# A fused attention and routed feed-forward kernel: turns written out, loop weights and small inputs issued by the synchronization engine, the first tile's reciprocal moved

## The diff under test

On the synchronization engine the six small inputs are now issued behind the stores of the first two tiles, and the ten pieces of `w_main` between the stores of later tiles; on ScalarE these issues and its wait for `s_win_in` are gone. The loop over the turns 0 to 5 is a Python loop on all five engines, so that six turns stand one after the other in each program. The reciprocal of tile 0, which stood behind the four token steps, the addition to `scale1` and the wait for the rotary rows, now stands ahead of them; the reciprocals of the later tiles stand ahead of the wait for their rotary rows and are otherwise where they were.

```diff
@@ synchronization engine
             for t in range(2):
                 store_kv(t, t)
+            sp.wait_ge(s_win_in, 48)
+            for dst, source in ((bq, "bq"), (bk, "bk")):
+                sp.dma_start(dst, a[source]).then_inc(s_weights, 16)
+            for dst, source in ((bv, "bv"), (bo, "bo"), (router, "router")):
+                sp.dma_start(dst, a[source].partition_broadcast(P)).then_inc(s_weights, 16)
+            sp.dma_start(expert_id[0:1, :], a["experts"]).then_inc(s_weights, 16)
+
+            def load_main(piece):
+                sp.dma_start(w_main[:, bass.ds(piece, 1)].rearrange("p a n -> p (a n)"),
+                             a["w_main"][bass.ds(piece, 1)].rearrange("a p n -> p (a n)")).then_inc(s_weights, 16)
             with sp.Fori(1, 4) as i:
                 two_tiles(i)
+                load_main(i * 2 - 2)
+                load_main(i * 2 - 1)
             store_kv(8, 0)
             store_q(6, 0)
+            load_main(6)
             store_kv(9, 1)
             store_q(7, 1)
+            load_main(7)
@@
             with sp.Fori(5, 7) as i:
                 two_tiles(i)
+                load_main(i + 3)
@@
-            with sp.Fori(0, (TURNS - 2) // 2) as i:
+            for i in range((TURNS - 2) // 2):
                 for u in range(2):
                     turn(i * 2 + u, 2)
                     store_turn(i * 2 + u)
@@ TensorE; the same on ScalarE, VectorE and GpSimd
-            with pe.Fori(0, (TURNS - 2) // 2) as i:
+            for i in range((TURNS - 2) // 2):
                 for u in range(2):
                     turn(i * 2 + u, u, 2)
@@ ScalarE
             norms(1, 0, 1)
-            act.wait_ge(s_win_in, 48)
-            for dst, source in ((bq, "bq"), (bk, "bk")):
-                act.dma_start(dst, a[source]).then_inc(s_weights, 16)
-            for dst, source in ((bv, "bv"), (bo, "bo"), (router, "router")):
-                act.dma_start(dst, a[source].partition_broadcast(P)).then_inc(s_weights, 16)
-            act.dma_start(expert_id[0:1, :], a["experts"]).then_inc(s_weights, 16)
-            with act.Fori(1, 1 + WPARTS // 2) as i:
-
-                for u in range(2):
-                    piece = i * 2 + u - 2
-                    act.dma_start(w_main[:, bass.ds(piece, 1)].rearrange("p a n -> p (a n)"),
-                                  a["w_main"][bass.ds(piece, 1)].rearrange("a p n -> p (a n)")).then_inc(s_weights, 16)
+            with act.Fori(1, 7) as i:
                 two_tiles(i)
-            two_tiles(6)
@@ VectorE
+            def invert_root(t, u):
+                dve.wait_ge(rooted.sem, rooted.at(t, 1))
+                nc.vector.reciprocal(inv[:, u], root[:, u]).then_inc(inverted.sem, 1)
+
+            invert_root(0, 0)
             step(nc.vector.tensor_scalar(tok[0:B, 0], iota_new, lens[0:B, 2:3], None, ALU.subtract))
@@
-            def invert(t, u):
-                dve.wait_ge(rooted.sem, rooted.at(t, 1))
-                nc.vector.reciprocal(inv[:, u], root[:, u]).then_inc(inverted.sem, 1)
+            def scale_rope(t, u):
@@
             for t in range(PAIRS):
+                if t > 0:
+                    invert_root(t, t % 2)
                 if t < 3:
                     dve.wait_ge(s_rope[t], 16 if t < 2 else 16 * (PAIRS - 2))
-                invert(t, t % 2)
+                scale_rope(t, t % 2)
```

More of the change, by code:

```diff
@@ L1223, in _ @@
             copy_outputs(0, 0, PAIRS_T - 1)
-            with act.Fori(0, (TURNS - 2) // 2) as i:
+            for i in range((TURNS - 2) // 2):
                 for u in range(2):
@@ L1603, in _ @@
             attend(1, 0)
-            with dve.Fori(0, (TURNS - 2) // 2) as i:
+            for i in range((TURNS - 2) // 2):
                 for u in range(2):
@@ L1822, in _ @@
             first_masks(1)
-            with pool.Fori(0, (TURNS - 2) // 2) as i:
+            for i in range((TURNS - 2) // 2):
                 for u in range(2):
```

## What the kernel has to compute

```python
q = rms(x @ Wq.T, q_norm_scale); k = rms(x @ Wk.T, k_norm_scale); v = x @ Wv.T
q, k = rope(q, pos), rope(k, pos)                 # pos = kv_lens + arange(T)
k_blocks[blk, :, off, :] = k; v_blocks[blk, :, off, :] = v
scores = where(in_window, q @ k_all.T * 256 ** -0.5, -inf)
a = softmax(scores) @ v_all @ Wo.T
x = x + causal_attention(a, Wq2, bq, Wk2, bk, Wv2, bv, Wo2, bo)
h = einsum("bsi,bio->bso", x, W[id]) + b[id][:, None]
idx = sort(top_k(h @ w_router, 8))                # per sequence
sel = h[b, idx]
out = x + h.at[b, idx].set(gate * transformer_block(sel) + (1 - gate) * sel)
```

## Where the time went without the edit

| | before |
|---|---|
| median of 3 runs | 969.6 us (967.37 to 970.82) |
| the profiled execution | 969.18 us |
| its span in the trace | 967.4 us |
| TensorE matmuls busy | 910.1 us (94%) |
| VectorE busy | 556.9 us (58%) |
| ScalarE busy | 393.3 us (41%) |
| GpSimd busy | 306.7 us (32%) |
| TensorE in the chain that ended last | 73% |
| mean granted TensorE clock | 0.978 |

### One profiled run, no edit

One profiled execution on the slowest core, in us unless ns is written; L12 is line 12 of the kernel. 1 busy time (PEld: TensorE's weight loads), 2 busy tenths in 40 slices (PEclk: granted clock), 3 DMA queues, 4 the chain that ended last, 5 costly groups with the idle time before them and its releaser, 6 DMA issues.

```text
span 967.4 us, 16802 instructions
## 1 busy us (share of the span) xinstructions
PE 910.1 (94%) x5242; PEld 561.3 (58%) x5242; DVE 556.9 (58%) x1372; ACT 393.3 (41%) x1424; POOL 306.7 (32%) x325
## 2 busy tenths in 40 slices
PE   6799999989999999999999999999984998999996
PEld 2344444557666666576476576665752445748862
DVE  5489761427648548468367386484543664606950
ACT  2678872544534534435345445444221014702100
POOL 6400037374454553663553555430103000000000
PEclk9899999979999999999999999999996999999999
DMA  6654434036246246256265363450855532024310
GB/s 205 193 179 166 150 119 125 23 117 220 57 144 216 56 153 209 79 171 198 82 201 152 118 215 87 152 197 17 284 201 202 193 138 88 2 89 152 112 82 22
DMA packets 48548, 134.64 MB, mean 139 GB/s; under 512 B 16011, under 2 KB 16107, under 8 KB 41058
## 3 DMA queue, kind: packets, MB, share of 16 engines
q1 hardware_dynamic: 30848, 97.62, 29.1%
q0 software_dynamic: 12576, 23.64, 8.5%
q10 hardware_dynamic: 5042, 12.33, 3.8%
HBM read 128.75 MB, written 21.55 MB: 155 GB/s over the span
## 4 chain that ended last, share of the span: by engine, by line
PE 73%; DVE 6%; issue 3%; ACT 2%; DMA 1%; POOL 1%; DVEq 0%; POOLq 0%; ACTq 0%
PE bank L687 6%; PE bank L715 6%; PE bank L758 6%; PE bank L917 6%; PE bank L982 6%; PE bank L696 6%; PE bank L743 6%; PE bank L660 4%; PE bank L649 4%; PE bank L671 4%; PE bank L623 3%; PE bank L706 3%; PE bank L968 3%; PE bank L1004 3%; PE bank L637 2%
## 5 line engine op out<-in xcount | busy, mean ns | idle before, releaser
L586 PE MATMUL bank<-arena 128*128 128x512 f32 x256 | 116.5, 609 | 13.7 <-DMA arena<-in_w_qkv 7.2
L1117 ACT ACTIVATE arena<-arena 128x320 f32<-128x320 f32 x128 | 71.0, 557 | 105.3 <-DVE arena L1466 104.9
L586 PEld LDWEIGHTS bank<-arena 128*128 128x128 f32 x256 | 48.8, 196 | 71.3 <-issue 63.7
L1734 POOL DMA_INDIRECT arena<-kv_new,arena x80 | 79.8, 998 | 30.2 <-issue 23.3
L1466 DVE CUSTOM_DVE_ANT_0 arena<-bank,arena 128x320 f32<-128x320 f32 x128 | 58.2, 490 | 44.8 <-PE bank L649 28.3
L1734 POOL DMA_INDIRECT arena<-in_cache,arena x64 | 66.0, 1030 | 29.5 <-issue 15.7
L1123 ACT COPY arena<-bank 128x384 f32<-128x384 f32 x128 | 59.9, 481 | 36.5 <-PE bank L671 36.3
L1840 POOL DMA_INDIRECT out<-arena x2 | 2.0, 1007 | 216.6 <-DVE arena L1725 216.6
L1791 POOL TENSOR_TENSOR arena<-arena 128x512 f32<-128x512 f32 x16 | 25.3, 1584 | 129.7 <-DVE arena L1531 129.7
L687 PE MATMUL bank<-arena 128*128 128x256 f32 x256 | 60.9, 396 | 3.9 <-issue 3.2
L1773 POOL TENSOR_SCALAR arena<-arena 128x320 f32<-128x320 f32 x32 | 45.0, 1408 | 59.9 <-DVE arena L1466 56.4
(11 more groups left out here) (191 smaller groups left out, 1684.9 us busy)
## 6 DMA issues: line engine op xcount, KB each, us to landing
arena<-in_w_exp SPq DMA_DIRECT2D x32, 1024.0 KB, 8.3
xh_rows<-arena SPq DMA_DIRECT2D x16, 512.0 KB, 2.7
arena<-in_f_qkv SPq DMA_DIRECT2D x8, 1024.0 KB, 9.1
arena<-in_w_main ACTq DMA_DIRECT2D x10, 512.0 KB
arena<-in_x_t ACTq DMA_DIRECT2D x16, 256.0 KB, 3.0
kv_new<-arena SPq DMA_DIRECT2D x16, 256.0 KB, 2.1
q_turned<-arena SPq DMA_DIRECT2D x16, 256.0 KB, 2.4
arena<-q_turned SPq DMA_DIRECT2D x16, 256.0 KB, 2.9
```

The costliest lines, as they stand in the source:

```text
L586: mm = pe.matmul(bank[2 * u + part][:], x_in[:, u, k, :], w_qkv[:, k, 512 * part:512 * part + 512], start=(k == 0), stop=(k == KD - 1))
L1117: nc.scalar.activation(cols, cols, ACT.Exp, bias=neg_c[:, s % 4:s % 4 + 1], scale=-1.0, accum_out=sum_c[:, s % 4:s % 4 + 1]).then_inc(expe ...
L1734: return pool.indirect_dma_start(out=dst, out_offset=None, in_=table, in_offset=bass.IndirectOffsetOnAxis(ap=idx, axis=0), bounds_check=to ...
```

## Timing with the edit

New time over old: 0.9856, so faster.

| | before | changed |
|---|---|---|
| median | 969.23 us (967.37 to 970.82, 4 runs) | 955.05 us (954.14 to 955.94, 4 runs) |
| ratio | 1 | 0.9856 (95% interval 0.984 to 0.9872) |
| span of the profiled execution | 967.4 us | 953.7 us |
| instructions in the span | 16802 | 15856 |
| TensorE matmuls busy | 910.1 us | 907.1 us |

What follows compares the result with a forecast made beforehand. The prediction took TensorE to bound the kernel, so only gaps between its matmuls count. It summed 8.5 us in the projection stage and 3.2 us in the turns to 11.7 us, giving 957.9, taken as 958.5 us, range 954.5 to 964.0.

Steps and rivals of the forecast that it cites:

- 0.6 us held back for VectorE: Stage of the last writers: some wait for VectorE, busy there, may come back, so 958.5 us instead of 957.9.
- The projection stage, predicted 8.5 us: Before the turns: two TensorE gaps and the slower clock vanish, 1.3 + 5.2 + 2.0 us, passed on to the end.
- The idle time: ScalarE, projection stage: 7.90 us waiting for block numbers and issuing transfers; TensorE loses 5.19 us before its fifth tile.
- The gap before the third tile, 1.3 us: Projection stage: TensorE's 1.33 us wait for the first tile's reciprocal, covered by starting that about 1.6 us earlier.
- The clock, 2.0 us: Tile after the fifth-tile gap: granted clock falls to 0.72, 9.03 us instead of 7.05; the 1.98 us vanish.
- The gaps at the back edges, 3.2 us: Starts of turns 2 and 4, behind the loop's back edge: four TensorE waits, 3.2 us in all, go when written out.
- The strongest rival, more straight code to fetch on five engines: Six turns: fetching three times the code leaves gaps of a microsecond or more each; 975 us, expected little (slower 0.03).
- The weights in the queue of the stores: Part of the strongest rival (975 us): weights ahead of the stores in one queue hold up ScalarE's buffers; slower 0.03.

## Review

### Why the prediction was right, and where its sum fell short

The prediction was 958.5 us (954.5 to 964.0), the measured time 955.05 us: inside, close to the lower end. The sum was 11.7 us (8.5 in the projection stage, 3.2 in the turns), less 0.6 us held back for VectorE. Measured were 14.2 us by the medians and 13.7 us by the two profiled spans.

**Main cause.** TensorE bounds the kernel, and the change removes times in which it stood still or ran at half clock. About half of the gain, 7.2 of 13.7 us, is one event: ScalarE stood idle 7.90 us in the projection stage, 2.9 us waiting for the block numbers and then 5.0 us issuing nine transfers that had been held up behind this wait (eight of them are now issued elsewhere), and TensorE's fifth tile began 5.19 us late and ran 1.98 us longer. With the early reciprocal and the moved issues but the loops kept, the kernel took 961.4 us against 969.0 (ratio 0.9923, 0.9906 to 0.9939). With only the turns written out it took 962.9 us (ratio 0.9944, 0.9928 to 0.9961). The two savings, 7.6 and 6.1 us, add up to 13.7 us: the parts are separate, within what the intervals can tell (by the traces the turns account for 4.9 us; in the profiled execution 2.0 us more lie behind the start of turn 7, where the clock did not fall in that execution, which is luck of the execution and not the change).

**The projection stage, predicted 8.5 us: right.** From first matmul to first fold of weights the time fell from 129.14 to 120.87 us, 8.27 us, which is the predicted 1.33 + 5.19 + 1.98 less a new gap of 0.26 us ahead of the transposed indices. The idle time was put down to waiting and issuing alike, and that was only partly so. With the wait for the block numbers taken out of the kernel before and the issues left on ScalarE, its idle time fell by 5.0 us to 2.88 us, since the first issues then ran beside its scaling. TensorE still had a gap of 2.46 us and the stage was 2.99 us shorter, but ScalarE had freed the banks 0.07 us after TensorE's last matmul; the load of the fifth input tile, issued behind the weights' and landing 8.7 us later, ended the gap. So the wait for the block numbers was what held ScalarE, and moving the weights also took them from ahead of the input tiles. With both done the gap is gone; which of the moved issues counted beside the wait, no run separates.

**The gap before the third tile, 1.3 us: right in the whole change, but not a gain by itself.** The reciprocal began at 19.34 us in place of 21.03 and the gap is gone. It stood in the sum as a gain beside the other, with no condition. With the reciprocal moved alone the first gap went too, but the later one grew from 5.19 to 7.71 us and one execution took 970.2 us against 969.0. ScalarE then waited for the same tables, and these came back 1.77 us later, 0.84 us of it because VectorE now waits for the root ahead of the token steps that make the tables, and the root came late in that execution. Two gaps in series ahead of one arrival aren't a sum; the term is earned only once the wait for the arrival is off ScalarE. In the changed kernel it was, so the total came out.

**The clock, 2.0 us: right.** Before, the granted clock was 0.72 in the 12 us around the gap, and the tile behind it took 9.03 us, the one before it 7.05. Without the gap the clock is 1.00 there and the tile takes 7.05 us: the level of 2.4 GHz is kept, where before it had gone to 1.2 GHz within the 5.19 us of idle time (39.09 to 44.28 us): it was 1.00 from 40 to 41 us, 0.66 in the next microsecond and 0.50 from 42 to 48 us. The Trainium skill (TensorE: Matmul & The Clock Gate, Part 1: The HAM clock gate) says that the clock has these two levels only and depends on how busy the engine has just been; the trace agrees: where the clock is low for whole stretches of 2 us, ahead of turn 0 and at its start, it is 0.50, and 1.00 on both sides of it.

**The gaps at the back edges, 3.2 us: right in place and size.** Put back on TensorE alone, the loop brought back all four, before and ten matmuls into the query projection of turns 2 and 4 and nowhere else, 2.54 us together. In the profiles of four kernels with all five loops they summed to 3.2 (before), 2.8, 2.2 and 4.0 us, so that 3.2 us is the size in one execution. The Trainium skill (Runtime: NRT & Kernel Launch, Instruction fetch mechanics) has it that a taken branch to code outside the buffered pages makes the engine fetch before it goes on, while straight code is fetched ahead. The trace agrees as far as it shows: gaps with nothing waited for just behind the branch, none in straight code, and in the 8 us around the start of turn 2 two 16 KB transfers of instructions where TensorE has its loop and one where it has none.

**What the sum lacked: about 1.4 us in the turns.** From turn 1 to turn 7 the time fell by 4.53 us, of which the gaps are 3.16. Two things make up 1.30 of the other 1.37 us. VectorE's loop is 0.86 us: in the changed kernel with this loop alone put back, each of turns 1 to 5 took 66.37 to 66.42 us instead of 66.21, and turns 0 to 6 together 1.02 us more. TensorE's own back edges are 0.44 us beyond their gaps: with its loop alone put back the stretch from turn 1 to turn 7 took 2.98 us more, and the four listed gaps are 2.54 us. In the loop VectorE begins the masked scores 0.45 us after the start of the reciprocal ahead of them and written out 0.29 us after; they are followed by the copy that TensorE waits for. The prediction read only waits that the profile lists; this one, under 0.2 us in a turn, is in no list of TensorE's waits and shows where the same turn of two kernels is laid row by row. What differs in the code is that the waits compare with registers in the loop and with constants outside it; the two forms were not timed apart from the loop. The loops of the other three engines were not put back alone; 0.07 us is left for them.

**What it expected and did not come.** The 0.6 us held back for VectorE in the stage of the last writers was not needed: its busy time from 48 to 72 us rose from 21.19 to 23.49 of 24 us, and TensorE had no gap there. The strongest rival, more straight code to fetch on five engines, did not come either: TensorE has no such gap in the written-out turns, and its instruction transfers, those of queue q8, fell from 47 to 41 packets. For the other four engines only the missing gap speaks. The weights in the queue of the stores held nothing up in the projection stage, whose 8.27 us are told to 0.03 us without them. From the first fold to turn 0 both kernels with the moved issues took 73.4 us and the kernel before 72.97, but to turn 1 they took 141.81 and 142.28 us and the kernel before 142.33: no loss is left.

**What is left.** 0.4 us is an earlier first matmul, which no part of the change touches and which varied from 6.6 to 7.5 us between kernels: luck, as far as the runs show. 0.5 us lies between the first fold and turn 1: 0.2 of it is turn 0's share of VectorE's delay, which is an inference from the other turns. The rest may be where the clock's low stretch happened to end, and that isn't shown apart. The 0.5 us by which the medians differ more than the spans isn't told apart from the spread of the runs.

### What to carry to other kernels

Look for an idle time of a computing engine that ends with "issue", and then at what stands ahead of the issues. Here a wait for tables held nine issues back, and the engine stood idle for the wait and the issues, 7.90 us; without the wait the issues ran partly beside its work, and 2.88 us were left. Ask too what is issued behind large transfers: an input tile behind the weights landed after 8.7 us and became the next thing to wait for. Before adding up gaps, ask which of them end at one arrival: only what is left when that is moved counts, and an instruction put earlier can hold back what stands behind it, if it has to wait itself. A hardware loop costs at its back edge, a little more than the gaps listed there, and, in this kernel, about 0.17 us a turn on VectorE, which TensorE waits for; three copies of a long body cost nothing measurable here.

### What the runs showed of the hardware that had not been expected

- The clock's fall behind a wait of the same length was not the same in all executions. After 2.63 us of waiting in turn 7 the mean granted clock of the 17 to 19 us around it was 0.91 in the profiles of six kernels, the one before and the changed one among them, and 1.00 in two others. From the start of turn 7 to the end the six took 288.1 to 288.8 us and the two 286.7 us. After 2.46 us before the fifth tile it fell too, and the tile took 8.81 us in place of 7.05.
- Issues of transfers ran beside ScalarE's own work when no wait stood ahead of them: six in 3.27 us from 27.89 us on, while it scaled the heads and copied the values until 30.37 us. Behind the wait the same engine stood idle through all of them.
- Each back edge on TensorE showed two gaps, not one: at the first matmul behind the branch, and again ten matmuls on (0.69 and 0.80 us, 0.55 and 0.50 us).
- With three copies of the body TensorE loaded fewer instructions than with the loop: 0.67 MB against 0.77 MB on queue q8, 41 packets of 16 KB against 47. At each back edge one more packet came than in straight code at the same place.
